# A transformer block on one core: a third projection bank in cross-attention, and reciprocals and normed rows kept in PSUM

### Which function is being tuned?

```python
h = _layernorm(x, ln1_g, ln1_b)
x = _attention(h, h, sa_wq, sa_wk, sa_wv, sa_wo, sa_bo) + x
h = _layernorm(x, ln2_g, ln2_b)
x = _attention(h, cond_emb, ca_wq, ca_wk, ca_wv, ca_wo, ca_bo) + x
h = _layernorm(x, ln3_g, ln3_b)
p = h @ ff_w1 + ff_b1
a, gate = (p[..., :D_FF], p[..., D_FF:])
h = a * jax.nn.gelu(gate, approximate=False) @ ff_w2 + ff_b2
return h + x
...
def _attention(xq, xkv, wq, wk, wv, wo, bo):
    ...
    attn = jnp.einsum('bihd,bjhd->bhij', q, k) * scale
    attn = jax.nn.softmax(attn, axis=-1)
    out = jnp.einsum('bhij,bjhd->bihd', attn, v).reshape(B, S, D_ATTN)
    return out @ wo + bo
```

### What was edited?

The rewritten kernel does this:

- Cross-attention, from its third turn on, takes three banks in turn for K Q V M D Y t (6, 7 and 2); its scores keep two banks instead of three.
- The maxima of a cross turn are reduced straight into the columns of one tile and turned once for both halves (16 rows instead of twice 8); the second reduction C and the second M fall away there, and two DMAs take the place of four.
- The reciprocals overwrite the denominators in their PSUM bank. R reads them there, is always on VectorE (in cross-attention it was on GpSimd), and frees the bank. The tile `recip` and its waits are gone.
- The normed rows are scaled in place in PSUM; the tiles `h_full` are gone.
- Each norm but the very first takes one square root over both halves.
- Self-attention waits at the start of a batch for the half of the rows that an item reads.
- All orders are written anew.

```diff
+PREP_BANKS = ((6, 7), (6, 7, 2))
...
+def prep_uses(order):
+
+    uses, count, wide, turn = {}, {bank: 0 for bank in PREP_BANKS[1]}, False, 0
+    for item in order:
+        if item[0] == "F" and wide:
+            wide, turn = False, 0
+        if item[0] not in PREP_KINDS:
+            continue
+        if item[0] == "K" and item[1] == NSELF + 2:
+            wide, turn = True, 2
+        banks = PREP_BANKS[wide]
+        bank = banks[turn % len(banks)]
+        turn += 1
+        uses[item] = (len(uses), bank, count[bank])
+        count[bank] += 1
+    return uses
...
-        SB = (0, 1, 2)
+        SB = {SELF: (0, 1, 2), CROSS: (0, 1)}
...
             def D(J, a):
                 a, piece = a
-                prep, _ = prep_of(("D", J, a))
+                prep = prep_of(("D", J, a))
                 if piece == 0:
                     wait_prep(dve, ("D", J, a))
-                    if plan_of(J) is SELF or J == NSELF and a == 0:
-                        after(dve, s_norm[0], 2 * J + a)
-                    else:
-                        dve.wait_ge(s_norm[1], 2 * (J - NSELF) + a)
-                part = slice(piece * P, (piece + 1) * P)
-                op = dve.reciprocal(recip[:, part], psum[:, prep, part])
-                op.then_inc(free_of(("D", J, a)) if piece == 3 else s_recip, 1)
+                part = psum[:, prep, piece * P:(piece + 1) * P]
+                dve.reciprocal(part, part).then_inc(s_recip, 1)
 
             def R(J, a):
-                dve.wait_ge(s_recip, 3 * (2 * J + a + 1))
-                wait_read(dve, ("D", J, a))
+                dve.wait_ge(s_recip, 4 * (2 * J + a + 1))
                 dve.wait_ge(s_pv_out, 2 * J + a + 1)
-                dve.tensor_tensor(pv_sb[a][:], pv_sb[a][:], recip[:], ALU.mult).then_inc(s_norm[J // NSELF], 1)
+                dve.tensor_tensor(pv_sb[a][:], psum[:, prep_of(("D", J, a)), :], pv_sb[a][:], ALU.mult).then_inc(free_of(("D", J, a)), 1)
...
-                    dve.tensor_reduce(m_part[:, a // 4, :, a % 4, 0], psum[:, xb, 0:2 * TC].rearrange("p (h k) -> p h k", h=2),
+                    if a == 0:
+                        wait_read(dve, ("M", J - 1, 0), ("M", J - 1, 0 if J > NSELF else 1))
+                    dve.tensor_reduce(m_cols[0][:, a:a + 9:8], psum[:, xb, 0:2 * TC].rearrange("p (h k) -> p h k", h=2),
                                       AX.X, ALU.max).then_inc(s_x_read, 1)
...
-                act.wait_ge(s_mv, 2 * q + c + 1)
-                act.activation(std[c][:], mv[c][:, :, 1], ACT.Sqrt, bias=eps[:]).then_inc(s_std, 1)
+                last = c if q == 0 else 1
+                tiles = slice(4 * c, 4 * last + 4)
+                act.wait_ge(s_mv, 2 * q + last + 1)
+                act.activation(std[:, tiles], mv[:, tiles, 1], ACT.Sqrt, bias=eps[:]).then_inc(s_std, last - c + 1)
...
-            def R(J, a):
-                pool.wait_ge(s_recip, 3 * (2 * J + a + 1))
-                wait_read(pool, ("D", J, a))
-                pool.wait_ge(s_pv_out, 2 * J + a + 1)
-                pool.tensor_tensor(pv_sb[a][:], pv_sb[a][:], recip[:], ALU.mult).then_inc(s_norm[J // NSELF], 1)
```

More of the change, by code:

```diff
@@ L182 @@
     "sp": "",
[L183 to L186, removed]
+    "pe": "t0.0@27.52 t0.1@33.52 t1.0@67.80 t1.1@90.20",
+    "dve": "n0@1.02 n1@1.93 z0@15.38 l0.0@32.04 l0.1@43.79 z1@52.38 l1.0@67.50 l1.1@94.46",
+    "act": "s0@7.92 a0.0@26.71 a0.1@46.20 a1.0@68.15 a1.1@93.00",
+    "pool": "b0@48.79 b1@96.63",
 }
@@ L189 @@
     "sp": "",
[L190 to L193, removed]
+    "pe": "t0.0@13.14 t0.1@23.09 t1.0@28.37 t1.1@32.39",
+    "dve": "n0@0.05 n1@1.03 z0@7.23 l0.0@16.07 z1@23.39 l0.1@26.31 l1.0@32.68 l1.1@33.28",
+    "act": "s0@5.00 a0.0@13.47 a0.1@25.17 a1.0@26.74 a1.1@31.82",
+    "pool": "b0@7.19 b1@26.42",
 }
@@ L196 @@
     "sp": "",
[L197 to L200, removed]
+    "pe": "t0.0@9.86 t0.1@13.20 t1.0@25.92 t1.1@34.30",
+    "dve": "n0@0.56 n1@1.60 z0@9.34 l0.0@15.07 z1@20.47 l0.1@29.77 l1.0@32.77 l1.1@35.02",
+    "act": "s0@8.42 a0.0@17.22 a0.1@27.79 a1.0@31.25 a1.1@33.93",
+    "pool": "b0@32.51 b1@72.82",
 }
@@ L264 @@
 PREP_KINDS = "KQVMDYtc"
+PREP_BANKS = ((6, 7), (6, 7, 2))
 ORDER = {e: stream(e) for e in ("sp", "pe", "dve", "act", "pool")}
-PREP_USE = {item: g for g, item in enumerate(i for i in ORDER["pe"] if i[0] in PREP_KINDS)}
+def prep_uses(order):
[13 more added lines that the diff above has]
+    return uses
+PREP_USE = prep_uses(ORDER["pe"])
 def after(eng, sem, value):
@@ L328, in block_kernel @@
         wo_lo = sb("wo_lo", [P, DM], F32R)
-        recip = sb("recip", [P, HALF])
         pv_sb = [sb(f"pv_sb{a}", [P, HALF]) for a in range(2)]
@@ L333, in block_kernel @@
         z = sb("z", [P, 4, DM])
-        hf = [sb(f"h_full{i}", [P, HALF]) for i in range(2)]
         ident = sb("ident", [P, P])
@@ L342, in block_kernel @@
         stats = sb("stats", [P, 4, 6])
-        mv = [sb(f"mean_var{c}", [P, 4, 2]) for c in range(2)]
-        std = [sb(f"std{c}", [P, 4]) for c in range(2)]
+        mv = sb("mean_var", [P, 8, 2])
+        std = sb("std", [P, 8])
         m_part = sb("m_part", [P, 2, 2, 4, 2])
         m_cols = [sb(f"m_cols{a}", [P, P]) for a in range(2)]
-        m_rows = [sb(f"m_rows{a}", [8, P], F32R) for a in range(2)]
+        m_rows = [sb(f"m_rows{a}", [16, P], F32R) for a in range(2)]
         psum = ctx.enter_context(nc.psum_tensor("psum", [P, 8, HALF], F32))
@@ L393, in block_kernel @@
         s_hhi = sem("h_hi_ready")
-        s_h = sem("h_ready")
         s_bias = sem("bias_added")
@@ L406, in block_kernel @@
         s_prep = sem("prep_ready")
-        s_free = [sem(f"prep_free{i}") for i in range(2)]
+        s_free = {bank: sem(f"prep_free{bank}") for bank in PREP_BANKS[1]}
         s_hi = sem("hi_ready")
@@ L420, in block_kernel @@
         s_recip = sem("recip_ready")
-        s_norm = [sem("self_norm_done"), sem("cross_norm_done")]
         s_o_hi = sem("o_hi")
@@ L439, in block_kernel @@
         CFILLS = 2 + 4
-        SB = (0, 1, 2)
+        SB = {SELF: (0, 1, 2), CROSS: (0, 1)}
         XB = {SELF: (3, 4), CROSS: (3,)}
         PVB = {SELF: (5, 5), CROSS: (5, 4)}
-        PREP = (6, 7)
         W = {SELF: (io["sa_wq"], io["sa_wk"], io["sa_wv"], io["sa_wo"]),
@@ L448, in prep_of, with wait_h @@
         def prep_of(item):
-            g = PREP_USE[item]
-            return PREP[g % 2], g
+            return PREP_USE[item][1]
         def wait_prep(eng, item):
-            eng.wait_ge(s_prep, PREP_USE[item] + 1)
+            eng.wait_ge(s_prep, PREP_USE[item][0] + 1)
         def wait_free(eng, item):
-            g = PREP_USE[item]
-            after(eng, s_free[g % 2], g // 2)
+            _, bank, earlier = PREP_USE[item]
+            if bank == 2 and earlier == 0:
+                eng.wait_ge(s_exp, 2 * U0[NSELF])
+            after(eng, s_free[bank], earlier)
         def wait_read(eng, *items):
-            for i in range(2):
-                uses = [PREP_USE[item] for item in items if PREP_USE[item] % 2 == i]
+            for bank in PREP_BANKS[1]:
+                uses = [PREP_USE[item][2] for item in items if PREP_USE[item][1] == bank]
                 if uses:
-                    eng.wait_ge(s_free[i], max(uses) // 2 + 1)
+                    eng.wait_ge(s_free[bank], max(uses) + 1)
         def free_of(item):
-            return s_free[PREP_USE[item] % 2]
+            return s_free[PREP_USE[item][1]]
+        def wait_h(eng, q, chunks=(0, 1)):
+            wait_read(eng, *[("t", q, (c, k)) for c in chunks for k in range(KD)])
         def half_before(J, a):
@@ L475, in last_reads @@
             J = PAIRS * (q - 1) - 1
-            return max(PREP_USE[i] for i in PREP_USE if i[0] in "KQV" and i[1] == J and (J < NSELF or i[0] == "Q"))
+            return max(PREP_USE[i][0] for i in PREP_USE if i[0] in "KQV" and i[1] == J and (J < NSELF or i[0] == "Q"))
         def x_rows(b, half, n=4):
@@ L524, in move_m @@
             def move_m(J, a):
+                plan = plan_of(J)
                 wait_read(sp, ("M", J, a))
                 if J:
-                    sp.wait_ge(s_s, 2 * (U0[J - 1] + plan_of(J - 1).kt * (a + 1)))
+                    sp.wait_ge(s_s, 2 * (U0[J - 1] + plan_of(J - 1).kt * (a + 1 if plan is SELF else 2)))
+                tiles = 4 if plan is SELF else 8
                 for h in range(2):
                     row = DH if h == 0 else 0
-                    sp.dma_start(qm[row:row + 1, h, a * HALF:(a + 1) * HALF].rearrange("o (t c) -> o t c", t=4).bitcast(F32),
-                                 m_rows[a][4 * h:4 * h + 4, :].bitcast(F32)).then_inc(s_m[a], 16)
+                    sp.dma_start(qm[row:row + 1, h, a * HALF:a * HALF + tiles * P].rearrange("o (t c) -> o t c", t=tiles).bitcast(F32),
+                                 m_rows[a][tiles * h:tiles * (h + 1), :].bitcast(F32)).then_inc(s_m[a], 16)
             def load_w1(j):
@@ L597, in K @@
             def K(J, a):
-                plan, (prep, _) = plan_of(J), prep_of(("K", J, a))
```

(99 more changed lines are left out.)

### What did one profiled run look like?

The page is one execution under the profiler, slowest core; times in us unless marked ns, Lnnn a source line. Parts: engine busy times, 40 slices in busy tenths (PEclk is TensorE's granted clock), DMA queues, the critical chain, the costliest instruction groups (busy, mean ns, idle before and its releaser), DMA issues.

```text
span 1468.8 us, 18903 instructions
## 1 busy us (share of the span) xinstructions
PE 1371.8 (93%) x6441; PEld 891.7 (61%) x6441; DVE 1026.2 (70%) x1665; ACT 850.8 (58%) x1507; POOL 879.6 (60%) x487
## 2 busy tenths in 40 slices
PE   4899999999999999999999999789888889889998
PEld 3565566666656656666665555446556545548887
DVE  6778787768777787887877746765766675656533
ACT  4466757656665665765665476654646664543532
POOL 5196687768768767776966895645554554362100
PEclk9899999999999999999999999977989776879999
DMA  2100000000000000000000000020000010000000
GB/s 82 33 12 1 19 12 1 19 12 19 1 11 19 1 12 19 1 11 19 12 1 4 16 7 23 16 68 26 16 11 26 17 39 16 14 8 1 15 15 29
DMA packets 34278, 25.19 MB, mean 17 GB/s; under 512 B 2743, under 2 KB 34183, under 8 KB 34183
## 3 DMA queue, kind: packets, MB, share of 16 engines
q1 hardware_dynamic: 34183, 23.99, 5.5%
HBM read 21.62 MB, written 2.10 MB: 16 GB/s over the span
## 4 chain that ended last, share of the span: by engine, by line
PE 76%; DVE 11%; POOL 5%; ACT 4%; issue 3%; DMA 0%; POOLq 0%; DVEq 0%; SPq 0%; ACTq 0%
PE psum L586 42%; PE psum L702 17%; PE psum L656 8%; PE psum L711 4%; DVE recip L925 4%; PE psum L786 3%; POOL acc L1254 3%; DVE m_part L898 2%; PE psum L659 2%; DVE q_hi_lo L888 2%; ACT q_hi_lo L1077 1%; DVE z L862 1%; POOL pv_sb L1261 1%; PE psum L740 1%; DVE h_lo L871 1%
## 5 line engine op out<-in xcount | busy, mean ns | idle before, releaser
L1254 POOL TENSOR_TENSOR acc<-acc,probs 128x1024 f32<-128x1024 f32 x192 | 461.6, 2404 | 50.5 <-ACT probs L1114 41.7
L1114 ACT ACTIVATE probs<-psum 128x512 f32<-128x512 f32 (+1 forms) x640 | 362.3, 598 | 203.7 <-PE psum L586 197.9
L898 DVE TENSOR_REDUCE m_part<-psum 128x1 f32<-128x512 f32 x512 | 340.3, 681 | 112.1 <-PE psum L656 107.9
L1254 POOL TENSOR_TENSOR acc<-probs 128x1024 f32<-128x1024 f32 (+1 forms) x64 | 152.7, 2386 | 210.2 <-ACT probs L1114 129.7
L925 DVE RECIPROCAL recip<-psum 128x128 f32<-128x128 f32 x256 | 229.3, 929 | 40.8 <-POOL pv_sb L1261 27.6
L702 PE MATMUL psum<-probs,val 128*64 128x512 f32 x1024 | 233.8, 598 | 0.0
L586 PE MATMUL psum<-q_hi_lo,k_hi_hi 128*128 128x512 f32 x512 | 208.9, 408 | 2.7 <-ACT probs L1114 2.5
L656 PE MATMUL psum<-k_hi_hi,q_hi_lo 128*128 128x512 f32 x512 | 202.8, 422 | 5.5 <-DVE m_part L898 3.5
L586 PE MATMUL psum<-q_hi_max,k_lo_minus 128*128 128x512 f32 x512 | 202.2, 395 | 0.0
L1266 POOL TENSOR_TENSOR o_lo<-pv_sb,o_hi 128x512 fp32r<-128x512 f32 x64 | 82.1, 1282 | 118.0 <-ACT o_hi L1128 117.7
L1128 ACT ACTIVATE o_hi<-pv_sb 128x512 fp32r<-128x512 f32 x64 | 40.4, 631 | 186.2 <-PE psum L586 76.6
(11 more groups left out here) (119 smaller groups left out, 2599.1 us busy)
## 6 DMA issues: line engine op xcount, KB each, us to landing
xr<-in_x SPq DMA_DIRECT2D x4, 512.0 KB, 4.0
wv_raw<-in_L_xattn_sa_wv SPq DMA_DIRECT2D x8, 256.0 KB, 3.0
wqk_raw<-in_L_xattn_sa_wq SPq DMA_DIRECT2D x16, 128.0 KB, 2.3
wqk_raw<-in_L_xattn_sa_wk SPq DMA_DIRECT2D x16, 128.0 KB, 2.4
q_hi_max<-m_rows SPq DMA_DIRECT2D x128, 2.0 KB
wo_raw<-in_L_xattn_sa_wo SPq DMA_DIRECT2D x16, 128.0 KB, 2.1
wqk_raw<-in_L_xattn_ca_wq SPq DMA_DIRECT2D x16, 128.0 KB, 2.5
wo_raw<-in_L_xattn_ca_wo SPq DMA_DIRECT2D x16, 128.0 KB, 2.5
```

Of the source, the lines that this page charges most:

```text
L898: dve.tensor_reduce(m_part[:, half, h, t, kh:kh + 1], psum[:, xb, :], AX.X, ALU.max).then_inc(s_x_read, 1)
L1114: act.activation(probs[buffer_of(J, u)][0:plan.ks, h, :], psum[0:plan.ks, SB[n % len(SB)], :], ACT.Exp, scale=SCALE).then_inc(s_exp, 1)
L1254: pool.tensor_tensor(total, last if kt == 1 else total, now, ALU.add).then_inc(s_acc, 1)
```

### What were the times without the change?

| | |
|---|---|
| time, median of 3 runs | 1469.85 us (1468.3 to 1470.72) |
| profiled execution, its own time | 1470.58 us |
| its span | 1468.8 us |
| PE busy | 1371.8 us (93%) |
| DVE busy | 1026.2 us (70%) |
| ACT busy | 850.8 us (58%) |
| POOL busy | 879.6 us (60%) |
| mean granted TensorE clock | 0.941 |

### What was expected?

The prediction took TensorE to bound self-attention, and to idle and run slower in cross-attention. Its terms, 24 us of idle, 7 us of clock and 4 us of roots, made 35 us: 1435 us, range 1402 to 1463 us.

### Faster or slower?

New time over old: 0.9369, so faster.

| | before | after |
|---|---|---|
| time, median | 1469.07 us (4 runs) | 1375.71 us (4 runs, 1373.69 to 1379.87) |
| ratio | | 0.9369, 95% interval 0.9343 to 0.9395 |
| profiled execution, span | 1468.8 us | 1373.0 us |
| mean granted TensorE clock | 0.941 | 0.988 |

What follows compares the result with a forecast made beforehand.

Steps and rivals of the forecast that it cites:

- Where the gain would be: Gain from cross-attention, about 455 us for 16 turns; self-attention, bounded by TensorE, only a few microseconds either way.
- The idle time: Cross-attention: TensorE idle behind reciprocals and maxima, 36 us over 455 us; two thirds counted as gone, 24 us.
- The clock: Cross-attention: with fewer idle gaps TensorE's clock should stay up longer; 7 us, estimated from 0.77 against 0.98.
- the ring: Cross-attention: GpSimd's product must read the single reciprocal tile before VectorE's next four reciprocals; VectorE waited 22.5 us in ten places.
- The way to the other side: Self-attention: longer hold of two banks costs 3 us in each of 16 turns, giving 1485 us; chance of slower 0.17.
- The roots: Norms: each but the first loses one square root and its table change; 4 us.

### Why was the prediction right in direction and too small?

**The main cause.** The forecast was 1435 us, a gain of 35 us; measured were 1375.71 us, a gain of 93. Cross-attention went from 450.4 to 355.9 us because TensorE's gaps of over 1.2 us in that stage went from 14 to 4 (37 us of them before, 12 us after), and with them went most of the stretches at half clock (some 150 us before, some 14 us after). It took at least three things at once: the reciprocals no longer wait for a product on GpSimd through one shared tile, a third bank takes the projections while the reciprocals hold one, and VectorE does the reciprocals of a turn's first half one at a time between the maxima. Taking any one of them back from the finished kernel lost most or all of the gain: 1447.45 us with the shared tile and GpSimd's product, 1464.15 us with two banks (1451.74 in the fastest run), 1474.74 us with the reciprocals in blocks (1454.08 in the fastest run), against 1375.71 us with all and 1469.07 us before. Each was taken back in an order written for all three, so these times show that each is needed there, and not what each is worth by itself.

**Where the gain would be.** It was forecast in cross-attention, with nothing in self-attention but a few microseconds. That held: self-attention ended 1.1 us earlier, and the feed-forward part changed by 0.2 us.

**The idle time.** The forecast was that two thirds of some 36 us of idle behind reciprocals and maxima would go, 24 us. Measured over the whole stage, these waits were 36.6 us and fell to 10.4, by 26.2 us; all of TensorE's idle time in cross-attention fell by 29.4 us. This term was right.

**The clock: the step that failed.** The forecast put 7 us on a clock that stays up longer with fewer gaps. TensorE's busy time in cross-attention fell by 65.1 us. The change takes away 16 transposes of about 0.33 us, some 5 us, so about 60 us are the same matmuls at a higher clock (0.83 to 0.98): the matmuls with the values took 599 ns instead of 775. The low clock stood in the windows of the kernel before; the error was to treat it as a small addition. Behind the gaps the clock stayed at 0.50 for 3 to 20 us, and the half clock cost cross-attention about as much (60 us) as all of TensorE's idle time (57.4 us). The way it works was forecast, its size was not: the sum of 35 us needed about 53 us more from this one term.

**Which part does it: a second step that failed.** The forecast showed one ring, the shared tile and the product on GpSimd, as what the reciprocals wait for, and named the third bank beside it. Cutting the ring alone gave 1483.83 us and left cross-attention at 450.6 us: TensorE's waits moved in part from the bank to the maxima (22.4 us instead of 17.6), and its clock did not rise (0.82); with the third bank besides it was 454.5 us. The new orders, which the forecast gave no price, had to come with them. On VectorE that is shown: with the reciprocals in blocks again and all else of the new kernel kept, cross-attention took 435.3 us in the fastest run. That the idle term came out right although the two parts it was first put on, ring and bank, gave nothing by themselves is in part luck. How much of the rest belongs to the orders of the other engines, to the single turn of the maxima or to the fewer roots was not tried by itself, nor was the old order with only VectorE's reciprocals moved.

**Is it the clock or the waits?** Both, and they do not add up singly. Useless matmuls in one of the gaps of the old kernel kept the clock at 1.00 in some turns, and these took 23.8 instead of 25.4 us; other gaps and slow turns were left, where the useless matmuls cost time themselves, and the kernel as a whole stayed at 1470.83 us. With waits removed, turns at the same full clock took 20.2 us. So at full clock the old waits, with useless work in one of them, still left a turn 3.6 us longer; what the old kernel would take with the full clock in every turn was not measured. A division of the 94.5 us into a part for waits and a part for the clock is therefore an account of TensorE's time, not of two causes.

**The way to the other side.** The forecast warned that the longer hold of a bank in self-attention might cost 3 us in each turn. With the reciprocals in place and the product behind them, in the old order, it did cost 15.1 us over 16 turns, with 17.3 us of waits for the product. In the kernel after, with its new order, self-attention ended 1.1 us earlier than before.

**The roots.** The forecast put 4 us on the square roots that the norms save. ScalarE has 6 table changes for them instead of 11, of 1.28 us each; what that gave cannot be told apart in the total.

### What carries over to other kernels?

Where TensorE idles a few microseconds in every turn of a loop, look in the windows at the clock behind the idle time, and price the slow stretch together with the gap: here some 60 us came back from the clock beside 29.4 us of idle time. A chain of waits with three links gave between nothing and 22 us of 93 when only one or two were cut, so before putting a price on a removed wait, ask what the waiting engine would stand behind next: a bank, or a block of long instructions in another engine's order. Long instructions that hold up short ones on which TensorE depends should be laid singly between them, or where TensorE has other work of that length: here their places on one engine decided 78 us in the fastest run and 99 us by the median.

### What was not expected of the hardware?

A gap of 2.1 us on TensorE, after 11 us at a granted clock of 1.00, was followed by 2.7 us at 0.50. "TensorE: Matmul & The Clock Gate" of the Trainium skill, in "What's actually happening", says that a throttled clock is the default and that activity releases it; the rows agree so far as the clock stands at one of two levels, 1.2 and 2.4 GHz, and fell after idle time.

A reciprocal of 128 columns took 0.95 us on VectorE, while the product of 512 columns took 0.69 us: some 5.5 times as much per column (0.95/128 against 0.69/512). "VectorE: DVE Perf Modes" of the Trainium skill, in "First, the fixed hardware budget", says that a reciprocal is an iterative divide with a repeat count of 8; 5.5 is of that order, though no run here shows the count itself. Writing it in place in PSUM cost the same as writing to SBUF: 940 ns in the mean against 929.

Some of the changed kernels spread more than the finished one. With reciprocals in blocks ten runs lay between 1454.08 and 1485.59 us, with two banks nine lay between 1451.74 and 1476.31 us, and the finished kernel's four between 1373.69 and 1379.87 us. The longer runs had the lower mean clock (with blocks 0.952 at 1454.08 us and 0.925 at 1485.59 us); why it differs from run to run is open.
